# Turning the row maxima of attention on TensorE instead of by transposing transfers

### What does this kernel compute?

```python
attn = jnp.einsum('bhqd,bhkd->bhqk', q, k) * scale
attn = jnp.clip(attn, -CLAMP, CLAMP)
attn = jax.nn.softmax(attn, axis=-1)
x = jnp.einsum('bhqk,bhkd->bqhd', attn, v).reshape(B, Nq, Cq)
return x @ Wo + bo
```

### Which lines change?

The two parts of the negated maxima are written to one tile, `neg_hi`, with the parts innermost. Four matmuls per unit (`turn_maxima`), each with two columns of `neg_hi` as weights and the 128 x 128 identity as the moving operand, put them as two rows into a bank of the keys' ring, and ScalarE copies the rows into rows 96 and 97 of `q_stack` (`copy_maxima`). VectorE's transpose and SyncE's transfers of `turned` are gone. The lags of all later phases are two slots shorter (TURN 7 to 5, KEYS 8 to 6, PV 11 and 12 to 9 and 10, SUMS 13 to 11, FOLD 14 to 12). The ring of three banks now has 17 places per unit, of which one is the turned maxima, with the waits to match. In the clipping path the maxima's rows use the same bank instead of bank 7.

```diff
-    TURN, KEYS, PV, SUMS, FOLD = 7, 8, (11, 12), 13, 14
+    TURN, KEYS, PV, SUMS, FOLD = 5, 6, (9, 10), 11, 12
...
     def key_bank(lane, kv):
-        return 4 + (KVT * lane + kv) % RING
+
+        return 4 + ((KVT + 1) * lane + kv + 1 + (kv >= KVT - 2)) % RING
+
+    def turn_bank(lane):
+        return 4 + ((KVT + 1) * lane - 2) % RING
...
-            def lay_out_maxima(head, slot, half):
-
-                unit = HALVES * head + half
-                sp.wait_ge(split_done, SPLITS * (unit + 1))
-                rows = q_stack[slot][PARTS:PARTS + 2, BANK * half:BANK * (half + 1)].bitcast(F32) \
-                    .rearrange("w (t g r) -> w t g r", t=QT, g=P // D)
-                for g in range(P // D):
-                    block = turned[half][D * g:D * g + 2 * QT, :]
-                    sp.dma_start(rows[:, :, g, :], block).then_inc(row_loaded[half], 16)
...
                 if kv == 0:
-                    pe.wait_ge(row_loaded[lane % HALVES], 64 * (BUFS * base + (slot - KEYS) // PER_HEAD + 1))
-                    if clipping:
-                        pe.wait_ge(row_copied, unit + 1)
-
-                need(pe, exp_done, KVT * unit + kv - RING + 1)
+                    pe.wait_ge(row_copied, unit + 1)
+
+
+                if kv:
+                    need(pe, exp_done, KVT * unit + kv - 2 + (kv >= KVT - 2))
...
-            def spread_maxima(base, slot):
+            def turn_maxima(base, slot):
 
                 unit, lane, r = unit_at(base, slot, TURN)
-                if unit is None or r or not clipping:
+                if unit is None or r:
                     return
-                pe.wait_ge(split_done, SPLITS * (unit + 1))
-                need(pe, gather_done, unit - 1)
+                pe.wait_ge(split_done, 5 * (unit + 1))
+
+                need(pe, exp_done, KVT * unit - 4)
+                bank = turn_bank(lane)
                 for t in range(QT):
                     cols = slice(P * t, P * (t + 1))
-                    for part in range(2):
-                        mm = pe.matmul(ps[:, 7, cols], wide[:, part, t, :], ident_r[:, :],
-                                       start=(part == 0), stop=(part == 1))
+                    if clipping:
+
+                        for part in range(2):
+                            mm = pe.matmul(ps[:, bank, cols], wide[:, part, t, :], ident_r[:, :],
+                                           start=(part == 0), stop=(part == 1))
+                    else:
+                        mm = pe.matmul(ps[0:2, bank, cols], neg_hi[:, t, :], ident_r[:, :],
+                                       start=True, stop=True)
                 mm.then_inc(row_turned, 1)
...
                 keys(base, slot, 1)
-                spread_maxima(base, slot)
                 values(base, slot, PV[0], (0, 1))
                 values(base, slot, PV[1], (2, 3))
                 fold_values(base, slot)
                 last_sums(base, slot)
+                turn_maxima(base, slot)
                 scores(base, slot, 2)
...
                 act.wait_ge(row_turned, unit + 1)
-                need(act, shift_done, KVT * (unit - 1))
-                act.copy(neg_rows[lane % 2][:, :], ps[:, 7, :]).then_inc(row_copied, 1)
+                if clipping:
+                    need(act, shift_done, KVT * (unit - 1))
+                    act.copy(neg_rows[lane % 2][:, :], ps[:, turn_bank(lane), :]).then_inc(row_copied, 1)
+                else:
+                    q = BANK * (lane % HALVES)
+                    act.activation(q_stack[lane // HALVES][PARTS:PARTS + 2, q:q + BANK],
+                                   ps[0:2, turn_bank(lane), :], ACT.Identity).then_inc(row_copied, 1)
...
-                    dve.tensor_reduce(neg[:, 0:QT], pair, AX_X, ALU.max, negate=True).then_inc(split_done, 1)
-                    dve.wait_ge(split_done, n + 2)
+                    need(dve, row_turned, unit)
+                    dve.tensor_reduce(neg_hi[:, :, 0], pair, AX_X, ALU.max, negate=True).then_inc(split_done, 1)
+                    dve.wait_ge(split_done, n * unit + 2)
                     dve.tensor_reduce(neg_lo[:, :, 0], neg_pair[:, :, :], AX_X, ALU.add).then_inc(split_done, 1)
-                    dve.wait_ge(split_done, n + 4)
-                    dve.tensor_reduce(neg[:, QT:2 * QT], neg_lo[:, :, :], AX_X, ALU.max).then_inc(split_done, 1)
-                dve.wait_ge(split_done, n + 5)
-                need(dve, row_loaded[half], 64 * (BUFS * base + slot // PER_HEAD))
-                dve.transpose(turned[half][:, :], neg[:, :].bitcast(F32)).then_inc(split_done, 1)
+                    dve.wait_ge(split_done, n * unit + 4)
+                    dve.tensor_reduce(neg_hi[:, :, 1], neg_lo[:, :, :], AX_X, ALU.max).then_inc(split_done, 1)
```

More of the change, by code:

```diff
@@ L543, in attend @@
     KVT = SK // P
-    TURN, KEYS, PV, SUMS, FOLD = 7, 8, (11, 12), 13, 14
+    TURN, KEYS, PV, SUMS, FOLD = 5, 6, (9, 10), 11, 12
     TAIL = FOLD + 1 - QT
     RING = 3
-    SPLITS = 6
     GP_ADDS = 5
@@ L550, in attend @@
     assert SK == 4 * BANK and HALVES == 2 and KVT == 16
-    assert BODY * KVT % RING == 0
+    assert BODY * (KVT + 1) % RING == 0
     def key_bank(lane, kv):
-        return 4 + (KVT * lane + kv) % RING
+        return 4 + ((KVT + 1) * lane + kv + 1 + (kv >= KVT - 2)) % RING
+    def turn_bank(lane):
+        return 4 + ((KVT + 1) * lane - 2) % RING
     def unit_at(base, slot, lag):
@@ L575, in attend @@
         neg_lo = sb("neg_lo", [P, QT, 1])
-        neg = sb("neg", [P, D], F32R)
-        turned = [sb(f"turned{i}", [P, D]) for i in range(HALVES)]
+        neg_hi = sb("neg_hi", [P, QT, 2], F32R)
         partial = sb("partial", [P, BANK])
@@ L595, in attend @@
         split_done = sem("split_done")
-        row_loaded = [sem(f"row_loaded{i}") for i in range(HALVES)]
         row_turned = sem("row_turned")
@@ L672, in step @@
                                  v_d[bass.ds(n, 1)].rearrange("h p n -> (h p) n")).then_inc(v_loaded[slot], 16)
-                if (n := at(base, slot, 2, BUFS, N_HEADS)) is not None:
-                    lay_out_maxima(n, (slot - 2) % BUFS, 1)
                 if (n := at(base, slot, BUFS, BUFS, N_HEADS)) is not None:
@@ L691, in step @@
                                 .then_inc(stored[half], 16)
-                if (n := at(base, slot, 1, BUFS, N_HEADS)) is not None:
-                    lay_out_maxima(n, (slot - 1) % BUFS, 0)
             def load_early_sums():
@@ L699, in load_early_sums @@
                     sp.wait_ge(stored[half], 64 * EARLY)
-                sp.wait_ge(const, 4 + 2 * BUFS)
+                sp.wait_ge(const, 3 + 2 * BUFS)
                 sp.wait_ge(max_done, 2 * STEPS)
@@ L707, in _ @@
             for half in range(HALVES):
-                sp.wait_ge(row_loaded[half], 64 * N_HEADS)
                 sp.wait_ge(stored[half], 64 * N_HEADS)
@@ L773, in values @@
                     need(pe, gather_done, unit)
-                    if clipping and not (isinstance(unit, int) and unit + 1 >= UNITS):
-                        pe.wait_ge(row_copied, unit + 2)
                 for r in rounds:
@@ L823, in _ @@
         def _(pe):
-            pe.wait_ge(const, 4 + 2 * BUFS)
+            pe.wait_ge(const, 3 + 2 * BUFS)
             by_path(pe, pe_steps)
@@ L906, in split_maxima @@
                 unit, first = BODY * base + slot // QT, slot - (QT - 1)
-                n = SPLITS * unit
-                half = slot // QT % HALVES
+                n = 5
                 pair = half_max[:, first:first + QT, :]
                 dve.wait_ge(max_done, 2 * QT * (unit + 1))
-                need(dve, split_done, n)
+                need(dve, split_done, n * unit)
                 if clipping:
@@ L914, in split_maxima @@
                                              ALU.max, ALU.max).then_inc(split_done, 1)
-                    dve.wait_ge(split_done, n + 1)
+                    dve.wait_ge(split_done, n * unit + 1)
                     need(dve, row_turned, unit)
-                    dve.tensor_scalar(neg[:, 0:QT], row_max[:, :], -1.0, None, ALU.mult).then_inc(split_done, 1)
-                    dve.wait_ge(split_done, n + 2)
-                    dve.scalar_tensor_tensor(neg[:, QT:2 * QT], row_max[:, :], -1.0, neg[:, 0:QT].bitcast(F32),
+                    dve.tensor_scalar(neg_hi[:, :, 0], row_max[:, :], -1.0, None, ALU.mult).then_inc(split_done, 1)
+                    dve.wait_ge(split_done, n * unit + 2)
+                    dve.scalar_tensor_tensor(neg_hi[:, :, 1], row_max[:, :], -1.0, neg_hi[:, :, 0].bitcast(F32),
                                              ALU.mult, ALU.subtract).then_inc(split_done, 1)
-                    dve.wait_ge(split_done, n + 3)
+                    dve.wait_ge(split_done, n * unit + 3)
                     for part in range(2):
-                        dve.tensor_copy(wide[:, part, :, :], neg[:, QT * part:QT * (part + 1)].bitcast(F32).unsqueeze(2)
+                        dve.tensor_copy(wide[:, part, :, :], neg_hi[:, :, part:part + 1].bitcast(F32)
```

(3 more changed lines are left out.)

### What did one profiled run look like?

The page is one execution under the profiler, slowest core; times in us unless marked ns, Lnnn a source line. Parts: engine busy times, 40 slices in busy tenths (PEclk is TensorE's granted clock), DMA queues, the critical chain, the costliest instruction groups (busy, mean ns, idle before and its releaser), DMA issues. The chain is left out here.

```text
span 3203.7 us, 51211 instructions
## 1 busy us (share of the span) xinstructions
PE 3073.5 (96%) x15461; PEld 1884.9 (59%) x15461; DVE 2015.7 (63%) x2924; ACT 1474.7 (46%) x2723; POOL 1868.3 (58%) x889
## 2 busy tenths in 40 slices
PE   6799979999999999999999999999788999999999
PEld 5678854444444444444444444444355888888887
DVE  8766657777777777777777777777377633333332
ACT  2222214666666666666666666666522311111111
POOL 4655645888888888888888888888742000000000
PEclk9899988999999999999999999999988999999999
DMA  4556664222222222222222222222195000000000
GB/s 161 197 197 220 216 217 117 54 60 60 60 59 51 49 60 60 60 60 55 48 57 60 60 60 59 49 52 60 54 273 208 1 27 27 27 27 27 27 14 14
DMA packets 145028, 259.34 MB, mean 81 GB/s; under 512 B 22067, under 2 KB 63027, under 8 KB 137653
## 3 DMA queue, kind: packets, MB, share of 16 engines
q1 hardware_dynamic: 144276, 249.90, 27.8%
q10 hardware_dynamic: 672, 8.39, 0.8%
HBM read 166.48 MB, written 91.23 MB: 80 GB/s over the span
## 5 line engine op out<-in xcount | busy, mean ns | idle before, releaser
L900 DVE TENSOR_REDUCE at_half_max<-ps 128x1 f32<-128x1024 f32 x1024 | 1217.0, 1220 | 470.1 <-PE ps L725 464.0
L843 ACT ACTIVATE at_probT<-ps 128x512 f32<-128x512 f32 x2048 | 1058.2, 603 | 465.9 <-PE ps L744 465.9
L639 POOL TENSOR_TENSOR at_gp_sum<-at_gp_sum,at_probT 128x1024 f32<-128x1024 f32 x512 | 1217.7, 2378 | 42.2
L725 PE MATMUL ps<-at_k_stack,at_q_stack 96*128 96x512 f32 x2048 | 706.7, 427 | 21.5 <-DMA at_k_stack<-kT_hi 19.3
L744 PE MATMUL ps<-at_q_stack,at_k_stack 98*128 98x512 f32 x2048 | 658.1, 402 | 3.1 <-ACT at_probT L843 2.1
L725 PEld LDWEIGHTS ps<-at_k_stack,at_q_stack 96*128 96x128 f32 x2048 | 350.2, 191 | 498.7 <-issue 311.1
L778 PE MATMUL ps<-at_probT,at_v_head 128*32 128x512 f32 x4096 | 492.5, 598 | 0.9 <-ACT at_probT L843 0.9
L744 PEld LDWEIGHTS ps<-at_q_stack,at_k_stack 98*128 98x128 f32 x2048 | 385.9, 189 | 176.8 <-ACT at_probT L843 105.8
L634 POOL TENSOR_TENSOR at_gp_sum<-at_probT 128x1024 f32<-128x1024 f32 x128 | 305.9, 2390 | 278.5 <-ACT at_probT L843 278.5
L1456 POOL TENSOR_TENSOR x_keep<-x_keep,b_half 128x2048 f32<-128x2048 f32 x8 | 37.7, 4713 | 606.7 <-DVE x_keep L1479 606.7
L1435 ACT ACTIVATE ff_y<-ps,b_t 128x512 f32<-128x512 f32 x128 | 88.0, 687 | 575.9 <-PE ps L1391 575.8
(11 more groups left out here) (173 smaller groups left out, 3628.9 us busy)
## 6 DMA issues: line engine op xcount, KB each, us to landing
at_k_stack<-kT_hi SPq DMA_DIRECT2D x128, 256.0 KB, 5.0
kT_hi<-kv_k_hi SPq DMA_DIRECT2D x16, 1024.0 KB, 4.2
kT_lo<-kv_k_lo SPq DMA_DIRECT2D x16, 1024.0 KB, 6.5
v_heads<-kv_v_out SPq DMA_DIRECT2D x16, 1024.0 KB, 5.7
at_q_stack<-qT_hi SPq DMA_DIRECT2D x128, 128.0 KB, 3.4
at_k_stack<-kT_lo SPq DMA_DIRECT2D x64, 256.0 KB, 4.3
at_v_head<-v_heads SPq DMA_DIRECT2D x64, 256.0 KB, 5.1
kv_c_in<-in_ctx_dram SPq DMA_DIRECT2D x16, 768.0 KB, 7.1
```

The source lines that it names most:

```text
L639: pool.tensor_tensor(gp_sum[lane % 2][:, :, :], gp_sum[lane % 2][:, :, :], pairs[:, 2 * i + 2:2 * i + 4, :], ALU.add).then_inc(gp_added, 1)
L725: mm = pe.matmul(ps[:, n, :], q_stack[buf][0:PARTS, rows], k_stack[buf][0:PARTS, BANK * n:BANK * (n + 1)], start=True, stop=True)
L843: act.activation(probT[lane % 2][:, kv, :], src, ACT.Exp).then_inc(exp_done, 1)
L900: dve.tensor_reduce(dst, src, AX_X, ALU.max).then_inc(max_done, 1)
```

### How long did it take before?

| what | value |
|---|---|
| median of 3 runs | 3206.68 us (3205.83 to 3207.79) |
| the profiled execution | 3205.83 us, span 3203.7 us |
| granted TensorE clock, mean | 0.980 |
| TensorE matmul busy | 3073.5 us (96%) |
| VectorE busy | 2015.7 us (63%) |
| ScalarE busy | 1474.7 us (46%) |
| GpSimd busy | 1868.3 us (58%) |

### What was expected?

The prediction took a full TensorE to bound the attention stage. It summed 3206.7 + 51 (four matmuls) + 13 (split) - 4 (shorter pipeline) = 3267 us, and predicted 3264 us, range 3228 to 3330 us.

### Faster or slower?

Change in run time: +0.73%.

| what | before | after |
|---|---|---|
| median | 3206.26 us (3204.82 to 3207.79, 4 runs) | 3230.12 us (3226.56 to 3231.54, 4 runs) |
| the profiled execution | 3205.83 us, span 3203.7 us | 3231.05 us, span 3229.3 us |
| ratio after to before, 95% interval | | 1.0073 [1.0055, 1.009] |

The changed kernel is slower by 24 us, 0.73%. The first lines are of its page: busy time by engine, and ScalarE's new copy in the list of the costliest groups.

The account below looks back on a forecast made before the run.

Parts of the forecast that it names:

- What paces the stage: Attention stage: TensorE sets the pace, busy all 840 us from 620 to 1460 us; VectorE and ScalarE have room.
- The price of a short matmul: Four 128-column matmuls per unit on TensorE: priced from transposes at 0.12 us each; 0.4 us per unit, 51 us in all.
- The gap for the change of shape: TensorE's stream at the four new matmuls: a gap, given no separate size, included in the 0.4 us per unit.
- The split in a short slot: Maxima's split moves from a 4.00 us slot to one of 3.07 us: TensorE late by about 0.1 us, 13 us in all.
- The transpose that went away: One VectorE transpose per unit removed: no steady-state TensorE work waits for it, so it gives back nothing.
- The shorter pipeline: Attention's lags two slots shorter: at most half a unit, 7 us, gained; 4 us taken back in the sum.
- The first term: Four new matmuls on TensorE: 0.4 us per unit, 51 us over 128 units.
- the second: Maxima's split in the 3.07 us slot: TensorE late by about 0.1 us, 13 us in all.
- The counter-case: Four matmuls hide in the value matmuls' drain, split stays hidden, only shorter pipeline counts: 3201 us; faster by over 0.2%: 0.05.

### Why was the prediction right in direction and wrong in size?

**What paces the stage: right.** The prediction said that TensorE is full in attention, so that whatever is added to its stream is paid. It is busy for 839 of 840 us (620 to 1460 us of the span) with the change as well, and the time rose by 24 us, 3206.26 to 3230.12.

**The main cause.** The loss is the price of four more matmuls per unit on a full TensorE: one unit's period rose from 14.09 to 14.26 us, over 124 full units 21 of the 24 us. Run with the new way of turning alone and all lags as before, the kernel took 3231.9 us beside 3205.61, and issuing the four matmuls twice in the changed kernel brought it to 3262.96 us, 33 us more, with a further 0.24 us in every unit (one of the four executions took 3255.23 us, for a reason that stays open; its units are 0.24 us longer as well). The transfers and the transpose that went away stood in no one's way in the old schedule, and gave nothing back there.

**The price of a short matmul: the step that failed.** The prediction priced each of the four like the transposes of 128 columns in the query projection, 0.12 us, named a gap for the change of shape, and put 0.4 us per unit into its sum, 51 us in all. A turning matmul takes 0.06 us, the four 0.24 us, and the net is 0.17 us per unit, as 0.07 us comes back in the steps behind value matmuls. The working had two smaller slips. Four times 0.12 us is 0.48 us already, so 0.4 us was below its own row and the gap had no size. And the 0.12 us is the length of a group over its count, with the end of the last transpose in it; from the first start to the start of the next matmul it is 1.73 us for 16 transposes, 0.11 us each, at a granted clock of 1.00:

```profile
101.39 1.97 PE L202 MATMUL ps<-ident,pq_x_in 128*128 128x128 f32 x16 [0.73 <-DVE pq_x_in L284]
103.12 0.48 PE L217 MATMUL ps<-pq_xT_hi,pq_w_hi 128*128 128x512 f32 x1
```

The trace of each line tells the two groups apart. First the transposes of the kernel before (smallest, median and largest duration in ns), then the turning matmuls:

```profile
L202 PEld LDWEIGHTS ps<-ident,pq_x_in x128: 137/144/231, 13.2 to 119.9; 128*128 128x128 f32 x128
L202 PE MATMUL ps<-ident,pq_x_in x128: 270/328/476, 13.3 to 120.1; 128*128 128x128 f32 x128
```

```profile
L747 PEld LDWEIGHTS ps<-at_ident_r,at_neg_hi x512: 80/83/123, 492.4 to 2311.4; 128*2 128x2 f32 x171
L747 PE MATMUL ps<-at_ident_r,at_neg_hi x512: 218/223/308, 492.8 to 2311.4; 128*2 128x128 f32 x171
```

A transpose loads 128 weight columns of full float, in 144 ns (the median); a turning matmul loads two, in 83 ns. That the longer load, and not the 128 moving columns, set the pace of the transposes is only argued: the rows differ in type as well, and no run took the two apart. The better rate was in the same kernel, in its long matmuls of the rounded float type (fp32r), which the turning matmuls use as well:

```profile
1508.12 0.63 PE L725 MATMUL ps<-at_k_stack,at_q_stack 96*128 96x512 f32 x2
...
1508.58 0.65 PE L744 MATMUL ps<-at_q_stack,at_k_stack 98*128 98x512 f32 x2
```

Two matmuls of 512 columns take 0.46 us from start to start, 0.23 us each, and a quarter of that is 0.06 us.

The Trainium skill, TensorE: Matmul & The Clock Gate, section "Wait — 56ns, not 53.3ns?", gives 55.6 ns from start to start for 128 columns at the full clock. Here four took 0.24 us, 60 ns each, with a granted clock of 1.00: the trace is some 8% above the page's figure.

**The gap for the change of shape: none.** The prediction reckoned with a loss there. The trace has the score pair's step to the keys' pair at 0.52 us behind the turn and 0.57 us behind value matmuls: 0.05 us come back. That the loads of the score pair start under the turning matmuls (a load at 1524.75 us, its matmul at 1524.81) fits this, but was not tested.

**The split in a short slot: right mechanism, wrong shape.** The prediction said that VectorE's split, now in a slot of 3.07 us, makes TensorE late by 0.1 us in every unit, 13 us. The weight load is late by just that, but its matmul is not, as the load was 0.23 us ahead of it. Only where the loop ends, after every sixth unit, does a further 0.35 us of VectorE's come on top, and then TensorE loses 0.34 us: 19 times, 6.5 us. With the lags a slot shorter still, so that the split lies beside value matmuls, those 19 late units were gone, and the kernel took 3225.7 us. The section "Architectural detail: the array is 16× 32×32, not 1× 128×128" of the same page of the Trainium skill says that TensorE's queue can pull weight loads ahead of matmuls in flight; the late load without a late matmul agrees with it.

**The transpose that went away: missed.** The prediction valued the VectorE transpose at nothing. In the old schedule that holds, but its absence is what makes the new lags bearable: with the new lags and the old way of turning the split with its transpose takes 1.02 us between two reductions and not 0.70, each unit loses 0.26 us on average, and the kernel took 3239.44 us beside 3205.61. The two halves of the change cost 26 and 34 us alone and 24 us together, so their prices must not be added.

**The shorter pipeline: about right.** Forecast 4 us. The first fold (the first matmul that adds up a unit's values) came 5.4 us earlier and the tail gave back 0.8 us. The first keys' matmuls came 7.3 us earlier (495.34 instead of 502.61 us), but TensorE then waited 1.4 us for a transfer of keys. With the old way of turning and the new lags nothing is gained at the start, as the first keys then wait 7.7 us for the rows' transfers.

**The sum.** Forecast 51 + 13 - 4 = 60 us; the trace has 21 + 6.5 - 4.6 = 23 us to the end of attention. The first term was more than twice too large and the second twice; the first, 30 of the 37 us that were too much, could have been read from the long matmuls in the trace of before. The counter-case, that the matmuls slip into the drain of the value matmuls for nothing, is refuted by the equal price of the first four and the second four. A difference of 2 us behind attention stays unexplained; that stretch also differed by up to 2 us between kernels with the same way of turning.

### What carries over to other kernels?

Price a new instruction on a full engine from rows that agree with it in weight columns, type and moving columns, not in the moving columns alone: the long matmuls of the same type gave the right rate, the transposes with a full load of full float nearly twice that. When phases move against each other, check each slot's spare time and not the engine's busy share, and look for the loop's end, where one extra gap falls into whichever slot is there. Work taken off an engine that has room can still be worth its time if the same change makes its slot shorter.

### What did the runs show of the hardware that was not expected?

A weight load that started 0.1 us late (0.91 us behind the previous pair's load, not 0.81) did not delay its matmul, whose distance stayed 1.04 us; one that was 0.41 us late (1.22 us, with the new lags and the old way of turning) made its matmul 0.18 us late. Four matmuls with only two weight columns cost the same 0.06 us each whether they stand directly behind the value matmuls or behind four others like them. VectorE shows a gap given as "issue" 19 times in attention, once per body of the loop, in every kernel here: 0.35 us as a rule with the new way of turning and 0.31 to 0.32 us with the old. It cost nothing under value matmuls, and 0.34 us of TensorE's time where it met the split in a slot of 3.07 us.
